# Moving work across four seams of a Macaron layer: count, fallback, first norm and last batch

## The chip, the cores and the metric

One core of a Trainium2 chip runs the whole program. It has five engines that run their own instruction streams and wait for one another through semaphores: TensorE (PE: matmuls and transposes), VectorE (DVE), ScalarE (ACT), GpSimd (POOL) and SyncE (SP, which only issues DMAs here). The metric is device time of one execution in microseconds (us). The time before is 628.9 us, the median of three runs (626.2 to 629.75).

## The reference, cut to what matters

The input x has 8 batches of 512 tokens of width 128. Three sublayers follow one another, each behind a layer norm:

```python
x = x + 0.5 * ffn(layernorm(x))     # mixture of experts
x = x + attn(layernorm(x))          # gated recurrence along the 512 tokens of a batch
x = x + 0.5 * ffn(layernorm(x))     # the same experts, same weights

# ffn
logits = x_flat @ Wr.T                       # router, 8 experts
topk_scores, topk_experts = top_k(softmax(logits), 2)    # normalised over the two
cap = 1280                                   # 1.25 * (4096 * 2 / 8)
y_fb = gelu(x_flat @ fw1 + fb1) @ fw2 + fb2  # fallback expert
for e in range(8):                           # in order of the tokens
    # the first 1280 tokens that chose e (and have not overflowed before) get
    # weight * (gelu(x @ W1[e] + b1[e]) @ W2[e] + b2[e]) added
    # a later one overflows: its result becomes y_fb, and no later expert takes it

# attn: up projection to two halves, a causal convolution of 4 taps and silu give act;
# three 2x2-block gates of act; a scan along the tokens gives the last state h_t[-1]
h = (h_t[:, -1:, :] + skip * act) * silu(z)
out = h @ w_down.T + b_down
```

## The kernel before

Every engine runs the same five stages: route (first), experts (first), recurrence, route (second), experts (second), and at the end the result is added to x and stored. x lies in SBUF as `x_res`, 32 tiles of 128 tokens; a batch is four tiles.

**Route.** For each batch b, VectorE makes the statistics (`stats`, L781, through `norm_stats`, L741) and from ScalarE's square root (`deviation`, L572) the scale (`scale`, L789); ScalarE normalises (`normalise`, L577) four tiles; TensorE transposes them (`turn`, L1083); ScalarE copies the columns to SBUF (`columns`, L591); TensorE multiplies by the router (`router`, L1090). VectorE picks the two best experts for batches 0 to 2 (`pick`, L792), then for 3 to 5, then for 6 and 7. The first ten tiles (`SURE`) can't overflow, so their slots are made early: `count_sure` (L1098) counts with three matmuls, VectorE makes `sure`, and GpSimd starts to scatter the normalised rows to `slot_rows` in DRAM (`scatter_slots`, L470, an indirect DMA for each tile and choice). In TensorE's order, `count_sure` stands behind `turn` of batch 6. When all logits are there, VectorE and TensorE make the slots of all tiles, expert by expert if any expert has over 1280 tokens (L862). `back` holds each token's slots, `fill` how many tiles must have landed before each sweep of the experts can be loaded, and `need` how many groups must be stored before a batch can be fetched.

**Experts.** Each expert has 1280 slots, worked in groups of 256: five sweeps over eight experts, 40 groups (`NG`). SyncE loads group n (L398) once group n − 4 is finished and, at the first of a sweep, enough tiles have landed. TensorE's loop (L1169) has `turn(n + 2)`, `up(n + 1)` (12 matmuls in split precision) and `down(n)` (16 matmuls). VectorE's loop (L950) has `take_x(n + 2)` and `take_y(n)`, ScalarE's (L621) four GELUs, the store of group n − 1, and for each group that has landed an increment of `progress`. Behind the loop stands the fallback (L959, L1180, L640, L403): each engine loads the number of overflowed tokens into a register, and for each 256 of them under an `If` runs one group with the fallback expert, one engine after another. When it has been stored ScalarE increments `progress` once more, so 41 stands for everything. GpSimd fetches the two rows of each token of a batch (`rows_for_norm`, `rows_for_out`, eight indirect DMAs each) as soon as `progress` has reached that batch's `need`.

**Between the expert stage and the recurrence.** `take(b)` (L978) adds the fetched rows to x and makes the statistics for the recurrence's norm. Of the eight, those of batches 0 and 1 stand inside the expert loop behind groups 36 and 38 (`EARLY`, L39). After the loop ScalarE loads a table with log and exp, makes the deviations (L696), normalises batch 0 and copies its columns; VectorE makes the scale (`scale_x`, L988); TensorE transposes.

**Recurrence.** For batch b TensorE does the convolution and projection (`head`, L1206) and the gates (L1223), ScalarE the activations with three table loads a batch, VectorE `totals`, `candidates` and, one batch behind, `recur` (L1017: a reciprocal by one Newton step, forget and drive terms, two scans, the mix). `down_proj` (L1235) is two batches behind, `add_out` (L1044) adds its result. After the loop come `recur(7)`, `add_out(6)` and the second routing, in which `add_out(7)` stands ahead of the statistics of batch 7.

**End.** VectorE adds the fetched rows of each batch to x (L1069) and SyncE stores it.

Of the kernel before, what the change touches and what calls it, by code (L numbers as in the profile page):

```python
# [38 lines left out]
EARLY = (NG - 4, NG - 2)  # L39
# [37 lines left out]
def macaron(nc, x, par, rows, w_ffn, w_up, w_down, out):  # L77
    ctx = ExitStack()
    with ctx:
# [76 lines left out]
        group_of = sb("group_of", [P, B, E])  # L156
        need_f = sb("need_f", [P, B])
# [49 lines left out]
        xgT_fb = act[2][:, 1, 0:GS]  # L207
        back_rows = [rows_of(h, TB) for v in (act[0], act[1], zs[0], zs[1], sig_f, sig_h, *sig_i) for h in halves(v)]
# [55 lines left out]
        class MoeSems:  # L264
            def __init__(self, m):
# [23 lines left out]
                self.fb_y = s("fb_y")  # L289

# [70 lines left out]
        def _(sp):  # L361
# [23 lines left out]
            def moe_stage(m):  # L385
                q = moe[m]
                sp.wait_ge(fill_ready, m + 1)
                for n in range(NG):
                    if n % E == 0:
                        tiles = sp.value_load(fill[m][0:1, n // E:n // E + 1], min_val=1, max_val=NT)  # L390
                        sp.wait_ge(landed, tiles + m * NT)
                        sp.sem_inc(held, 1)
# [6 lines left out]
                sp.wait_ge(landed, (m + 1) * NT)  # L399
                sp.wait_ge(fb_known, m + 1)  # L400
                count = sp.value_load(fb_count[m][0:1, 0:1], min_val=0, max_val=FB_SLOTS)

                def fb_group(g, u):  # L403
                    if not isinstance(g, int):
                        sp.wait_ge(q.fb_turned, g)
                    sp.dma_start(xg_fb[u], slots_of(slot_rows, FB_TILE0 * P + g * GS, GS)).then_inc(q.fb_loaded[u], 16)
                    sp.sem_inc(held, 1)
                fallback(sp, count, fb_group)

# [158 lines left out]
        def _(ac):  # L568
# [18 lines left out]
            def route_stage(m):  # L587
# [19 lines left out]

            def moe_stage(m):
# [3 lines left out]
                def store_y(n):  # L612
                    e, tile = group(n)
                    ac.wait_ge(q.y_ready, n + 1)
                    ac.dma_start(slots_of(slot_rows, tile * P, GS), y_sb[n % 2]).then_inc(q.y_stored[n % 2], 16)

                def stored(n):
                    ac.wait_ge(q.y_stored[n % 2], (n // 2 + 1) * 16)
                    ac.sem_inc(progress, 1)

                for n in range(NG):  # L621
# [8 lines left out]
                    if n >= 1:  # L630
                        store_y(n - 1)
                    if n >= 2:
                        stored(n - 2)
                store_y(NG - 1)
                stored(NG - 2)
                stored(NG - 1)
                ac.wait_ge(fb_known, m + 1)
                ac.wait_ge(q.down_done, NG)
                count = ac.value_load(fb_count[m][0:1, 0:1], min_val=0, max_val=FB_SLOTS)
                def fb_group(g, u):  # L640
                    for c in range(NI):
                        if c % 2 == 0:
                            ac.wait_ge(q.fb_up, g * NI + c + 2)
                        ac.activation(hT[0][:, c, :], ps_h[0][c], ACT.Gelu,
                                      bias=p_sb[:, C_B1 + E * NI + c:C_B1 + E * NI + c + 1]).then_inc(q.fb_gelu, 1)
                    ac.wait_ge(q.fb_y, g + 1 + 1)
                    ac.dma_start(slots_of(slot_rows, FB_TILE0 * P + g * GS, GS), y_sb[0]).then_inc(q.y_stored[0], 16)
                    ac.wait_ge(q.y_stored[0], g * 16 + 16 * NG // 2 + 16)
                    hold()
                fallback(ac, count, fb_group)  # L650
                ac.sem_inc(progress, 1)

# [72 lines left out]
        def _(dv):  # L725
# [49 lines left out]

            def route_stage(m):
# [4 lines left out]
                def stats(b):  # L781
                    if m == 1 and b == B - 1:
                        add_out(b)
                        dv.wait_ge(a_x2, B)
                    if m == 0 and b % 2 == 0:
                        dv.wait_ge(x_in[b // 2], 16)
                    norm_stats(q.norm, b, b % 2)

                def scale(b):  # L789
                    norm_scale(q.norm, b, b % 2)  # L790
# [24 lines left out]
                if m == 1:  # L815
                    dv.wait_ge(a_x2, B - 1)
                stats(0)
                stats(1)
                scale(0)
                stats(2)  # L820
                scale(1)
                stats(3)
                scale(2)
                stats(4)
                scale(3)
                stats(5)
                scale(4)
# [470 lines left out]
```

## Time and profile before

| what | value |
|---|---|
| median of the runs | 628.9 us |
| profiled execution: its own time, its span | 629.85 us, 628.1 us |
| mean granted TensorE clock | 0.904 of 2.4 GHz |
| busy: PE, PEld (weight loads) | 481.6 us (77%), 403.2 us (64%) |
| busy: DVE, ACT, POOL | 331.2 us (53%), 292.7 us (47%), 265.5 us (42%) |
| first expert load, first convolution | 61.8 us, 222.2 us |
| second routing's first statistics, second expert stage's first load | 374.4 us, 432.3 us |
| last fetch, last store to the output issued | 621.3 us, 624.9 us |

The span lies within the profiled execution's own time, from the first to the last instruction. A line of the timeline gives the start in the span, the duration, the engine, the line of the kernel, the operation with what it writes and reads, and in brackets how long that engine had stood idle and what released it ("issue": nothing that the profile shows). Several instructions in a row stand on one line with their count, and the duration is then from the first to the last. A "q" behind an engine means its queue of DMA issues. The granted clock is a share of 2.4 GHz: 0.50 is 1.2 GHz.

### The profile page before, as it was taken

What the parts mean: (1) busy time and instruction counts of PE and PEld (TensorE: products, weight loads), DVE (VectorE), ACT (ScalarE), POOL (GpSimd) and SP (SyncE); (2) the same over time, 40 slices, a digit from 0 to 9 for tenths busy, and PEclk for the clock granted to TensorE, in tenths of its full rate; (3) what the DMA queues carried; (4) which work ended last, traced back from release to release, by engine and by line L of the source; (5) the groups of instructions that cost most, each with busy time, mean ns of one, the idle gap of its engine ahead of it and who ended that gap; (6) DMA issues with size and microseconds to landing.
All of it is one profiled execution on the core that took longest, in us unless ns stands there. A gap on an engine that the chain in (4) does not pass through costs nothing.

```text
span 628.1 us, 9553 instructions
## 1 busy us (share of the span) xinstructions
PE 481.6 (77%) x3142; PEld 403.2 (64%) x3142; DVE 331.2 (53%) x978; ACT 292.7 (47%) x609; POOL 265.5 (42%) x306
## 2 busy tenths in 40 slices
PE   1750999999998399999999827613979999999610
PEld 0740899999998344554444427512979999999510
DVE  5555553333335307999999886566313333332183
ACT  3630344444443248888888727400525354444200
POOL 3047777676001713444300000277776444440344
PEclk9999999999999879999999976555979999999775
DMA  9993344435232200111000000012324343432243
GB/s 271 288 361 125 106 126 125 120 89 128 71 85 64 77 14 21 30 32 28 26 1 0 1 0 1 16 52 84 110 94 133 102 118 99 122 102 86 58 116 94
DMA packets 77363, 56.15 MB, mean 89 GB/s; under 512 B 7424, under 2 KB 70784, under 8 KB 77184
## 3 DMA queue, kind: packets, MB, share of 16 engines
q1 hardware_dynamic: 46816, 27.96, 15.2%
q0 software_dynamic: 8192, 16.79, 9.0%
q10 hardware_dynamic: 22304, 10.75, 5.7%
q8 instruction: 27, 0.44, 0.3%
q14 instruction: 24, 0.20, 0.1%
HBM read 27.56 MB, written 27.92 MB: 88 GB/s over the span
## 4 chain that ended last, share of the span: by engine, by line
PE 47%; DVE 22%; POOL 10%; DMA 10%; issue 8%; ACT 3%; POOLq 0%; ACTq 0%; DVEq 0%; SPq 0%
PE bank L1162 18%; POOL slot_rows L490 7%; PE bank L1151 5%; PE bank L1152 5%; PE bank L1153 5%; DMA total<-slot_rows 3%; DVE x_res L975 3%; PE bank L1213 3%; PE bank L1138 3%; DVE scan L1032 2%; DVE stats L744 2%; DMA slot_rows<-xn,sure 2%; DMA seed<-slot_rows 2%; POOL sig_i L506 2%; PE bank L1231 2%
## 5 line engine op out<-in xcount | busy, mean ns | idle before, releaser
L940 DVE TENSOR_TENSOR y_rot<-bank,r_sb 128x256 f32<-128x256 f32 x80 | 33.9, 424 | 170.9 <-PE bank L1162 170.9
L628 ACT ACTIVATE fgt<-bank,p_sb 128x256 f32<-128x256 f32 x160 | 63.0, 475 | 119.4 <-PE bank L1153 119.4
L506 POOL DMA_INDIRECT yg<-slot_rows,back x64 | 63.9, 999 | 108.6 <-DVE x_res L975 89.2
L628 ACT ACTIVATE cand<-bank,p_sb 128x256 f32<-128x256 f32 x160 | 63.0, 475 | 80.1 <-PE bank L1153 80.0
L1151 PE MATMUL bank<-x_hi,w_hi 128*128 128x256 f32 x320 | 98.5, 308 | 2.4 <-DVE x_lo L920 2.3
L490 POOL DMA_INDIRECT slot_rows<-xn,sure x40 | 39.3, 983 | 140.2 <-DVE sure L841 127.8
L1152 PE MATMUL bank<-x_lo,w_hi 128*128 128x256 f32 x320 | 91.3, 285 | 0.0
L1153 PE MATMUL bank<-x_hi,w_lo 128*128 128x256 f32 x320 | 91.2, 285 | 0.0
L1162 PE MATMUL bank<-w_two,fgt 128*128 128x128 f32 x640 | 79.3, 278 | 0.0
L1162 PE MATMUL bank<-w_two,cand 128*128 128x128 f32 x640 | 77.9, 275 | 0.0
L1162 PEld LDWEIGHTS bank<-w_two,fgt 128*128 128x128 f32 x640 | 76.3, 195 | 0.0
L1162 PEld LDWEIGHTS bank<-w_two,cand 128*128 128x128 f32 x640 | 74.8, 192 | 0.0
L1151 PEld LDWEIGHTS bank<-x_hi,w_hi 128*128 128x128 f32 x320 | 62.4, 195 | 3.3 <-DVE x_lo L920 2.6
L1152 PEld LDWEIGHTS bank<-x_lo,w_hi 128*128 128x128 f32 x320 | 63.0, 197 | 0.0
L1153 PEld LDWEIGHTS bank<-x_hi,w_lo 128*128 128x128 f32 x320 | 62.2, 194 | 0.0
L1213 PE MATMUL bank<-xnT,conv_up 128*128 128x512 f32 x128 | 60.8, 621 | 0.7 <-ACT xnT L655 0.7
L1231 PE MATMUL bank<-act,gate_w 128*128 128x512 f32 x96 | 43.9, 593 | 0.1
L1213 PEld LDWEIGHTS bank<-xnT,conv_up 128*128 128x128 f32 x128 | 24.6, 198 | 29.1 <-issue 28.0
L918 DVE CAST x_hi<-bank 128x256 fp32r<-128x256 f32 x80 | 33.3, 416 | 18.8 <-PE bank L1138 18.5
L1138 PE MATMUL bank<-ident,total 128*128 128x128 f32 x80 | 17.7, 306 | 28.9 <-DMA total<-slot_rows 28.6
L920 DVE TENSOR_TENSOR x_lo<-bank,x_hi 128x256 fp32r<-128x256 f32 x80 | 33.9, 424 | 2.7
L1231 PEld LDWEIGHTS bank<-act,gate_w 128*128 128x128 f32 x96 | 17.6, 190 | 20.1 <-issue 17.3
(215 smaller groups left out, 823.8 us busy)
## 6 DMA issues: line engine op xcount, KB each, us to landing
slot_rows<-y_rot ACTq DMA_DIRECT2D x82, 128.0 KB, 2.7
slot_rows<-zeros SPq DMA_DIRECT2D x2, 2560.0 KB, 16.0
total<-slot_rows SPq DMA_DIRECT2D x40, 128.0 KB, 2.3
seed<-slot_rows SPq DMA_DIRECT2D x40, 128.0 KB, 2.3
x_res<-x SPq DMA_DIRECT2D x4, 512.0 KB, 6.2
w_two<-w_ffn SPq DMA_DIRECT2D x8, 256.0 KB, 9.8
out<-x_res SPq DMA_DIRECT2D x8, 256.0 KB, 2.4
slot_rows<-zeros SPq DMA_DIRECT2D x1, 1408.0 KB, 15.6
```

The source lines that it names most:

```text
L490: po.indirect_dma_start(out=slot_rows, out_offset=bass.IndirectOffsetOnAxis(ap=idx[:, i:i + 1], axis=0), in_=xn_all[i // TB][:, i % TB, :] ...
L506: po.indirect_dma_start(out=dst[:, t, :], out_offset=None, in_=slot_rows[0:NST * P, :], in_offset=bass.IndirectOffsetOnAxis(ap=back[:, k, ...
L628: ac.activation(hT[s][:, c, :], ps_h[s][c], ACT.Gelu, bias=p_sb[:, C_B1 + e * NI + c:C_B1 + e * NI + c + 1]).then_inc(q.gelu_done, 1)
L920: return dv.tensor_tensor(lo, x, hi, ALU.subtract)
L940: dv.tensor_tensor(y_sb[s], ps_y[s], b2[:, e * D:(e + 1) * D].unsqueeze(1).to_broadcast([P, GT, D]), ALU.add).then_inc(q.y_ready, 1)
L1138: ins = pe.transpose(ps_x[s][:, t * P:(t + 1) * P], xg[u][:, t, :], ident[:])
L1151: pe.matmul(ps_h[s][c], hi, x_hi[s][:], start=True, stop=False)
L1152: pe.matmul(ps_h[s][c], hi, x_lo[s][:], start=False, stop=False)
L1153: pe.matmul(ps_h[s][c], lo, x_hi[s][:], start=False, stop=True).then_inc(q.up_done, 1)
L1162: ins = pe.matmul(ps_y[s][:, t, :], hT[s][:, c, t * P:(t + 1) * P], w_two[e][:, c * D:(c + 1) * D], start=(c == 0), stop=(c == NI - 1))
L1213: pe.matmul(ps_c[c][:], conv_up[:, k, c * P:(c + 1) * P], xnT[s][:, k:k + S], start=(k == 0), stop=False)
L1231: pe.matmul(dst[:], gate_w[:, j, c, :], act[b % NACT][:, c, :], start=True, stop=True).then_inc(a_gate, 1)
```

## The change

- **Count forward.** In both routings `count_sure` stands behind `turn` of batch 4. VectorE makes the statistics of batches 0 to 4 and the scales of 0 to 3 ahead of the first pick; the rest come later than before. ScalarE normalises a batch before it reads the next deviation.
- **Fallback in the last sweep.** TensorE runs it ahead of group 32's part of its loop, VectorE behind `take_y(31)`, ScalarE behind GELU 32; SyncE loads its rows between groups 33 and 34. It uses the odd group's buffers and has a y buffer (`y_fb`, in `act[2]`) and a semaphore of its own. Its increment of `progress` comes between those of groups 31 and 32, so `need` is one higher for a group in the last sweep (two more instructions in `finish_route`).
- **First recurrent norm in the last sweep.** `EARLY` is now groups 34 and 36. In the first stage ScalarE makes both deviations behind group 37 and normalises batch 0 behind group 38, VectorE scales behind group 37, TensorE transposes ahead of `down(39)`; ScalarE copies the columns ahead of the last store.
- **Last batch interleaved.** `recur` is cut into `invert`, `terms`, `scans` and `mix`; for batch 7 the second routing's statistics 0 to 4 and scales 0 to 3 stand between them, `down_proj(7)` behind TensorE's `turn` 3 and `router` 2 of the routing, and `add_out(7)` behind the first count.
- In the second expert stage the results of batches 0 and 1 are added behind groups 34 and 36 (`join_out`).

```diff
-EARLY = (NG - 4, NG - 2)
+LAST = NG - E
+EARLY = (LAST + 2, LAST + 4)
...
+        y_fb = rows_of(act[2][:, 1, GS:2 * GS], GT)
...
                 for n in range(NG):
+                    if n == LAST + 2:
+                        sp.wait_ge(landed, (m + 1) * NT)
+                        sp.wait_ge(fb_known, m + 1)
+                        count = sp.value_load(fb_count[m][0:1, 0:1], min_val=0, max_val=FB_SLOTS)
+                        fallback(sp, count, fb_group)
...
                 for b in range(B):
+                    normalise(q.norm, b, xn_all[b])
                     if b + 1 < B:
                         deviation(q.norm, b + 1, (b + 1) % 2)
-                    normalise(q.norm, b, xn_all[b])
...
+                    if n == LAST:
+                        ac.wait_ge(fb_known, m + 1)
+                        count = ac.value_load(fb_count[m][0:1, 0:1], min_val=0, max_val=FB_SLOTS)
+                        fallback(ac, count, fb_group)
+                    if n == LAST + 1:
+                        ac.sem_inc(progress, 1)
+                    if m == 0 and n == NG - 3:
+                        ac.preload_act_table_set("natural_log_exp_and_others")
+                        deviations(0)
+                        deviations(1)
+                        ac.preload_act_table_set("gelu_and_others")
+                    if m == 0 and n == NG - 2:
+                        normalise(a_norm, 0, xn[0])
+                if m:
+                    last_rows(m)
...
             moe_stage(0)
+            columns(0)
+            last_rows(0)
             ac.wait_ge(bias_made, NC_ * KSZ)
-            ac.preload_act_table_set("natural_log_exp_and_others")
-            deviations(0)
-            normalise(a_norm, 0, xn[0])
-            deviations(1)
-            columns(0)
...
                 dv.wait_ge(q.logit, 2 + 3)
                 pick(0, 0, first)
-                scale(5)
+                route_scale(m, 4)
+                route_stats(m, 5)
                 pick(1, 0, first)
...
-                stats(7)
-                scale(6)
+                if m:
+                    add_out(B - 1)
+                route_scale(m, 5)
+                route_stats(m, 6)
                 dv.wait_ge(sure_counted, m + 1)
                 slots(sure_slot, ps_sure, SURE)
                 dv.tensor_copy(sure[:], sure_slot[:]).then_inc(sure_ready, 1)
-                scale(7)
+                route_scale(m, 6)
+                route_stats(m, 7)
+                route_scale(m, 7)
...
+                step(dv.tensor_scalar(used_last[:], used[:], float(GPE), None, ALU.is_ge))
+                step(dv.tensor_tensor(group_of[:], group_of[:], used_last[:], ALU.add))
...
+                    if n == LAST - 1:
+                        dv.wait_ge(fb_known, m + 1)
+                        count = dv.value_load(fb_count[m][0:1, 0:1], min_val=0, max_val=FB_SLOTS)
+                        fallback(dv, count, fb_group)
                     if m == 0 and n in EARLY:
                         take(EARLY.index(n))
+                    if m and n in EARLY:
+                        join_out(EARLY.index(n))
+                    if m == 0 and n == NG - 3:
+                        scale_x(0)
...
+                if b == B - 1:
+                    route_stats(1, 0)
                 totals(b)
...
-            recur(B - 1)
+            route_stats(1, 1)
             add_out(B - 2)
+            invert(B - 1)
+            route_scale(1, 0)
+            route_stats(1, 2)
+            route_scale(1, 1)
+            terms(B - 1)
+            route_stats(1, 3)
+            route_scale(1, 2)
+            scans(B - 1)
+            route_scale(1, 3)
+            route_stats(1, 4)
+            mix(B - 1)
...
-                    if b == 6:
+                    if m and b == 3:
+                        down_proj(B - 1)
+                    if b == 4:
                         count_sure()
...
                 for n in range(NG):
+                    if n == LAST:
+                        pe.wait_ge(wfb_in, 16)
+                        pe.wait_ge(fb_known, m + 1)
+                        pe.wait_ge(q.y_ready, LAST - 1)
+                        count = pe.value_load(fb_count[m][0:1, 0:1], min_val=0, max_val=FB_SLOTS)
+                        fallback(pe, count, fb_group)
                     if n + 2 < NG:
                         turn(n + 2)
                     if n + 1 < NG:
                         up(n + 1)
+                    if m == 0 and n == NG - 1:
+                        turn_x(0)
                     down(n)
```

The fallback blocks and the work on the first norm that stood behind the loops are gone from there, and `down_proj(7)` from behind the recurrence's loop.

## Rows read from the trace of the kernel before

**Rows 1.** The chain that ended last, by engine, whole span.
```profile
PE 47%; DVE 22%; POOL 10%; DMA 10%; issue 8%; ACT 3%; POOLq 0%; ACTq 0%; DVEq 0%; SPq 0%
```

**Rows 2.** Timeline of the first routing: start, duration, engine, line; idle before in brackets.
```profile
34.19 0.24 DVE L811 TENSOR_TENSOR r_b<-oh,bank 128x80 f32<-128x80 f32 x1 [5.02 <-PE bank L1102]
...
61.78 1.94 SPq L398 DMA_DIRECT2D total<-slot_rows  x4
```

**Rows 3.** The chain in order of time, first routing: start, duration, what.
```profile
59.39 2.26 DMA slot_rows<-xn,sure
```

**Rows 4.** Timeline, end of the first expert stage to the first convolution.
```profile
196.73 1.57 ACT L628 ACTIVATE cand<-bank,p_sb 128x256 f32<-128x256 f32 x4 [1.81 <-PE bank L1153]
...
203.17 0.38 DVE L749 BATCH_NORM_AGGREGATE mv<-stats 128x2 f32<-128x6 f32 x4 [0.50 <-DVE stats L744]
...
204.37 0.19 PEld L1151 LDWEIGHTS bank<-x_hi,w_hi 128*128 128x128 f32 x1 [2.17 <-DVE x_lo L920]
...
207.63 1.95 PE L1162 MATMUL bank<-w_two,cand 128*128 128x128 f32 x16
...
215.65 1.28 ACT L706 ACT_TABLE_LOAD   x1 [8.65 <-issue]
...
222.17 6.40 PE L1213 MATMUL bank<-xnT,conv_up 128*128 128x512 f32 x8 [0.69 <-ACT xnT L655]
...
228.55 3.68 PE L1213 MATMUL bank<-xnT,conv_up 128*128 128x512 f32 x8
```

**Rows 5.** Timeline, last recurrent batch and second routing.
```profile
359.22 1.23 DVE L1015 TENSOR_TENSOR total<-sig_f,sig_i 128x1024 f32<-128x1024 f32 x1 [1.80 <-ACT sig_i L684]
...
363.72 1.23 DVE L1021 TENSOR_TENSOR ninp<-total,seed 128x1024 f32<-128x1024 f32 x1 [1.48 <-ACT seed L694]
...
374.43 0.87 DVE L744 BATCH_NORM_STATS2 stats<-x_res 128x6 f32<-128x128 f32 x4
...
377.81 1.65 ACT L583 ACTIVATE xn<-x_res,nbias,rstd 128x128 f32<-128x128 f32 x4
...
381.24 1.12 PE L1087 MATMUL bank<-ident,xn 128*128 128x128 f32 x4 [1.07 <-ACT xn L583]
...
382.14 1.72 PE L1094 MATMUL bank<-p_sb,xnT 128*128 128x8 f32 x8
...
388.80 0.26 DVE L796 TENSOR_REDUCE wk<-bank 128x12 f32<-128x96 f32 x1 [2.91 <-PE bank L1094]
...
408.46 0.23 DVE L796 TENSOR_REDUCE wk<-bank 128x8 f32<-128x64 f32 x1 [2.47 <-PE bank L1094]
...
428.68 0.96 POOL L490 DMA_INDIRECT slot_rows<-xn,back  x1 [0.64 <-DVE back L883]
...
432.33 1.92 SPq L398 DMA_DIRECT2D total<-slot_rows  x4
```

**Rows 6.** Timeline of the end: GpSimd's fetches and the fallback.
```profile
579.35 0.95 POOL L506 DMA_INDIRECT sig_h<-slot_rows,back  x1 [17.74 <-ACTq L619]
...
584.06 0.41 PE L1184 MATMUL bank<-ident,act 128*128 128x128 f32 x2 [1.49 <-issue]
...
598.97 0.42 DVE L965 TENSOR_TENSOR y_rot<-bank,r_sb 128x256 f32<-128x256 f32 x1 [5.07 <-PE bank L1192]
...
602.34 0.95 POOL L506 DMA_INDIRECT sig_i<-slot_rows,back  x1 [13.29 <-ACTq L651]
...
621.31 0.94 POOL L506 DMA_INDIRECT sig_i<-slot_rows,back  x1 [0.30 <-issue]
```

**Rows 7.** Stretches: us, busy time of PE, PEld, DVE, ACT, POOL, then PEclk, DMA.
```profile
588.00:592.60 4.60, 3.78 (x16) 3.49 (x16) 0.08 (x1) 0.65 (x2) 0.95 (x1) 0.50 0.10 29
...
595.00:599.40 4.40, 3.00 (x21) 2.36 (x19) 0.43 (x2) 1.68 (x4) 0.00 (x0) 1.00 0.02 4
```

**Rows 8.** Timeline, VectorE behind its two loads of the overflow count.
```profile
49.11 0.18 DVE L873 TENSOR_SCALAR over<-live 128x32 f32<-128x32 bf16 x1 [1.69 <-issue]
...
414.72 0.17 DVE L864 TENSOR_TENSOR elig<-match_e,live 128x32 bf16<-128x32 bf16 x1 [0.76 <-DVE n_over L857]
```

More of the change, by code:

```diff
@@ L398, in moe_stage @@
                     sp.dma_start(xg[n % XG], slots_of(slot_rows, tile * P, GS)).then_inc(loaded[n % XG], 16)
[L399 to L408, printed above, removed]
             for m in range(2):
@@ L610, in moe_stage, with fb_group @@
                 ac.preload_act_table_set("gelu_and_others")
[L612 to L619, printed above, removed]
+                def fb_group(g, u):
+                    for c in range(NI):
+                        if c % 2 == 0:
+                            ac.wait_ge(q.fb_up, g * NI + c + 2)
+                        ac.activation(hT[1][:, c, :], ps_h[1][c], ACT.Gelu,
+                                      bias=p_sb[:, C_B1 + E * NI + c:C_B1 + E * NI + c + 1]).then_inc(q.fb_gelu, 1)
+                    ac.wait_ge(q.fb_y, g + 1)
+                    ac.dma_start(slots_of(slot_rows, FB_TILE0 * P + g * GS, GS), y_fb).then_inc(q.fb_stored, 16)
+                    ac.wait_ge(q.fb_stored, g * 16 + 16)
+                    hold()
                 for n in range(NG):
@@ L630, in moe_stage @@
                     if n >= 1:
-                        store_y(n - 1)
+                        store_y(m, n - 1)
                     if n >= 2:
[L633 to L651, printed above, removed]
+                        stored(m, n - 2)
+                    if n == LAST:
[3 more added lines that the diff above has]
+                    if n == LAST + 1:
+                        ac.sem_inc(progress, 1)
+                    if m == 0 and n == NG - 3:
[7 more added lines that the diff above has]
+                    last_rows(m)
             def columns(b):
@@ L976, in add_rows, with join_out @@
                 return ins
+            def join_out(b):
+                for k in range(TOP_K):
+                    dv.wait_ge(yg_in[b % 2][k], landed_by(1, b))
+                    if k:
+                        dv.wait_ge(join_step, B + b + 1)
+                    add_rows(back_rows[b * TOP_K + k], k, b).then_inc(joined if k else join_step, 1)
             def take(b):
@@ L1050, in _ @@
             conv_biases()
+            route_stats(0, 0)
+            route_stats(0, 1)
+            for b in range(4):
+                route_scale(0, b)
+                if b + 2 < 5:
+                    route_stats(0, b + 2)
             route_stage(0)
             moe_stage(0)
-            scale_x(0)
             for b in range(B):
@@ L1191, in fb_group, with turn_x @@
                         for c in range(NI):
-                            ins = pe.matmul(ps_y[0][:, t, :], hT[0][:, c, t * P:(t + 1) * P],
+                            ins = pe.matmul(ps_y[0][:, t, :], hT[1][:, c, t * P:(t + 1) * P],
                                             w_fb[:, I + c * D:I + (c + 1) * D], start=(c == 0), stop=(c == NI - 1))
                     ins.then_inc(q.fb_down, 1)
-                fallback(pe, count, fb_group)
-            def turn(b):
+                    pe.wait_ge(q.fb_y, g + 1)
+                turn(0)
+                turn(1)
+                up(0)
+                for n in range(NG):
+                    if n == LAST:
[4 more added lines that the diff above has]
+                        fallback(pe, count, fb_group)
+                    if n + 2 < NG:
+                        turn(n + 2)
+                    if n + 1 < NG:
+                        up(n + 1)
+                    if m == 0 and n == NG - 1:
+                        turn_x(0)
+                    down(n)
+            def turn_x(b):
                 s = b % 2
@@ L1252, in _ @@
             pe.wait_ge(bias_made, NC_ * KSZ + NC_)
-            turn(0)
             for b in range(B):
@@ L1257, in _ @@
             down_proj(B - 2)
-            down_proj(B - 1)
             route_stage(1)
```

111 lines of the change are left out of this document (50 added, 61 removed).

## Prediction

> **What bounds the kernel now.** I read the chain of waits first, by engine: TensorE 47% of the span, VectorE 22%, GpSimd and the DMAs 10% each [rows 1]. No one engine bounds it: the reader is to see a row of stages, each with its own limit, and between them seams where one engine works and the others stand. So I went on with the timeline of each seam, in order.
>
> First routing: VectorE waits 5.02 us for the counting matmuls before it can make the first slots [rows 2]. The first expert load (61.78) leaves 0.13 us after a scatter has landed (59.39 + 2.26 = 61.65) [rows 2, 3]: scatters set this start. First expert stage to recurrence: in steady state ScalarE's four GELUs take 1.57 and it then waits 1.81, so a group costs 3.4 and TensorE sets the pace; the last `down` starts at 207.63, and the first convolution only at 222.17, after a table load that ScalarE reached with 8.65 us of idle time behind it [rows 4]. Recurrence to second routing: VectorE's chain of the last batch begins at 363.72 and the first statistics at 374.43; the first top-2 pick starts at 388.80, the last at 408.46, both waiting for TensorE's router; GpSimd's later scatters wait for `back`, and the first load leaves at 432.33 [rows 5]. End: batch 5 is fetched from 579.35, released by a stored group; batch 6 only from 602.34, released by the increment behind the fallback; from there 16 fetches run back to back to 621.31, 1.265 each [rows 6]. In that fallback TensorE's granted clock is 0.50 (1.2 GHz) for one stretch and 1.00 (2.4 GHz) in the next [rows 7].
>
> **Step 1, count forward (first routing).** The count moves from behind `turn` 6 to behind `turn` 4, two batches earlier; VectorE does one more scale and one more statistics ahead of the slots, and ScalarE now normalises before it reads the next deviation, which puts the third router some 0.7 later. Walking the new order with the durations of the same steps in the second routing (statistics 0.87, normalise 1.65, turn 1.12, router 1.72 [rows 5]), the slots come 2.7 earlier; the wait of 5.02 is the upper end, and 0 the lower, if the early scatters only queue in the start-up DMA traffic. As the first load is bound by a scatter, what is gained passes on. I take **−2.0**.
>
> **Step 2, first expert stage to recurrence.** What is put into the last sweep: (a) no token overflows in this stage (counts worked out from the reference's inputs: fullest expert 1172 of 1280), so TensorE, VectorE and ScalarE each load the count and skip three bodies before group 34 is transposed. TensorE's price has no row. The nearest: VectorE took 1.69 to load a count and skip one body, 0.76 to load it and enter [rows 8]. Three skips at most 1.69 + 2 × 0.93 = 3.6; at least 0, if TensorE's sequencer reads ahead of its array. I take 1.5, by the one skip. (b) `take` moves from groups 36 and 38 to 34 and 36. One `take` held VectorE until 203.55 and made TensorE wait 2.17 for the next split [rows 4]; before, only the first did that, now both do: 1.5 + 2.17 = 3.67. (c) ScalarE gets two table loads (1.28 each) and four small activations in group 37. The second pair of those waits for the second `take`: 203.55 + 3.67 = 207.2; plus 0.6 and a load of 1.28 gives 209.1. Then GELU 38 (1.57) to 210.7, a store and the normalise (1.65) to 212.85, GELU 39 to 214.4. So the last `down` starts at 214.45 instead of 207.63 and ends near 216.25 (1.8 a group). But everything that stood between it and the convolution is then done, for ScalarE copies the columns during that `down`: the convolution starts at 216.25 instead of 222.17, **−5.9**. (d) The first eight convolution matmuls took 6.40 before, after 10 us of idle TensorE, and the next eight 3.68 [rows 4]. With TensorE working until then I expect them at the faster pace: −2.7. ScalarE stands behind its last store meanwhile (y at 216.7, landing some 2, table load 1.28: 220.0) and is ready as the convolution ends (219.9), so this passes on; VectorE had 18 us of idle time here. Step: **−8.6**; −5.9 if the clock has dropped, and (a) moves it between −10.1 and −3.8.
>
> The Trainium skill (ScalarE: Activation LUTs, What ACT_TABLE_LOAD costs) states 1.28 us for a load and about 1.38 more for a drain, and speaks against (c). The row at 215.65 has the 1.28; the drain does not show in it. By the page the second load would hold GELU 38 about 1.4 longer, and the sum below would be 617.0 instead of 615.6.
>
> The recurrence itself keeps its order until its last batch.
>
> **Step 3, last batch and second routing.** Statistics of batch 0 go where VectorE waited 1.80 for the sigmoids, those of batch 1 where it waited 1.48 for the seeds [rows 5]: free. `add_out` 6 (0.7), three statistics (0.87 with 0.4 of aggregation and waits, 1.3) and four scales (0.4) go between the recurrence's steps, on the path: 0.6 + 3 × 1.3 + 4 × 0.4 = 6.1, and 0.7 where scale 1 waits for ScalarE. The recurrence so ends near 380.7 instead of 373.8. In exchange the routing is ready: scales 0 to 3 come at about 368, 371, 374.5 and 377, normalise 3 ends at 378.9, turn 3 and router 2 at 381.8, so the first pick starts at 381.9 instead of 388.80, −6.9. `down_proj` 7 (some 3.8 at the half clock) now stands on TensorE before turn 4; it lies beside the pick (1.75) and scale 4 and normalise 4 (2.1), which end at 385.8, as it does. Behind it the four remaining turn-and-router pairs follow the scales; the last router ends at 401.4 instead of 408.4 and the last pick moves by 7.0. Early slots start the scatters about 10 earlier, but the eleventh pair still waits for `back` [rows 5], which follows the last pick: −7.0 for the first load too. The two instructions added to `finish_route` (0.2 each) lie in VectorE's wait for that load. Step: **−7.0**, between −5.5 (each scale meets ScalarE late) and −8.5.
>
> **Step 4, fallback in the last sweep of the second stage.** Here 340 tokens overflow (experts 3 and 4, worked out from the inputs), so two groups run. Before, it took TensorE 1.49 + (599.39 − 584.06) = 16.8 at the end [rows 6]. The same chain (transpose, copy, `up`, GELU, `down`, add, one engine after another) now stands in front of group 34, so nothing overlaps it either: F = 16.8, or 14.3 if it all ran at the pace of its second group, or 19 if the clock drops behind it too. Two joins (eight adds each, without the statistics of a `take`) add about 0.4 each, 0 to 1.3. Who waits: the fetch needs. Batch 5 needs group 36, batches 6 and 7 everything. Before, batch 5 was fetched while the fallback ran. Now group 36 is behind it: 579.35 + 16.8 + 0.4 = 596.6, eight fetches of 1.265 end at 606.7, and batch 6 starts there instead of at 602.34: **+4.3**. (The last group is stored near 603, so GpSimd is late, not the increment.) The earlier joins gain nothing, as VectorE waited for fetches at the end anyway. Ends: F = 14.3 gives +1.6, F = 19 with both joins +7.
>
> **Sum.** −2.0 − 8.6 − 7.0 + 4.3 = −13.3. The profiled execution took 629.85 (span 628.1 and 1.75 around it), 0.95 above the median of the runs, 628.9; I carry the difference to the median: **615.6**.
>
> **Rivals.** *Half clock and dear branches.* The convolution starts at 1.2 GHz (+2.7) and the skips cost their upper end (+2.1), or the clock drops behind the fallback (+2.2): 618.3 to 622.6. For it: the drop at 588 followed only 1.5 us of idle TensorE [rows 6, 7]; against it: the second fallback group, with gaps too, ran at 1.00. The Trainium skill (Runtime: NRT & Kernel Launch, Instruction fetch mechanics) says that a taken branch to outside the fetched window stalls for a fetch; the 1.69 against 0.76 of [rows 8] agrees in sign. *Cheap fallback.* Inline, with warm TensorE, it takes 14.3 and the skips nothing: −2.7 − 1.5 gives 611.4. For it: its first `down` at half clock had no need to. *It does not reach the end.* If the scales in the last batch each wait for ScalarE and the recurrence stretches until the pick is no earlier, step 3 gives 0: 622.6. Against it: only one such wait comes out of the walk. *Slower: half clock after the fallback.* The eight groups behind it would cost 3.4 more each if TensorE stays at 1.2 GHz there: +27, 643. It decides from five groups on (17 against 13.3). For it, [rows 7] show that the clock falls in just this work; against it, it came back within it.
>
> **How the numbers follow.** Forecast (612.5 to 618.5 as its own range) 0.45; half clock, dear branches or no step 3 gain 0.28; cheap fallback 0.15; the gains and the later batch 5 cancel to within 0.5% (3.1 us, about what a measurement of this kernel can tell) 0.06; slower 0.06. Best ends together: −2.7 − 10.1 − 8.5 + 1.6 = −19.7, 609.2; the second case reaches 622.6. Range 609 to 623. Faster 0.88, same 0.06, slower 0.06.
>
> **What would show it.** Right: first convolution matmuls about 8 (6 + 2) earlier, at 3.6 for eight; VectorE's first pick before the recurrence's last `down_proj`; GpSimd with no idle time between batch 5 and 6. Wrong: idle time ahead of batch 6 would mean the last store, not the fetches, sets the end; TensorE at 0.50 in groups 34 to 39; a wait of several us at ScalarE's second table load. If the gap between last `down` and convolution is not gone, step 2 falls.

## The result and the profile after

The changed kernel takes 604.94 us, median of four runs (602.78 to 607.25), against 627.55 for the kernel before in the same comparison: ratio 0.9642, interval [0.958, 0.9703]. Two later comparisons gave 0.9692 [0.9661, 0.9723] and 0.9639 [0.9597, 0.9681]. One run of the last kernel below took 690.47, at a mean granted clock of 0.741 where that kernel's others have 0.928 or 0.929, and its ratio leaves it out. The forecast of 615.6 had the direction, but its range ended at 609: the change gives 19 to 23, not 13.3.

The chain of waits by engine, kernel after; TensorE's share has grown from 47% to 51% [rows 1], and the DMAs' has halved:

```profile
PE 51%; DVE 22%; POOL 9%; issue 8%; DMA 5%; ACT 3%; POOLq 0%; DVEq 0%; SPq 0%; ACTq 0%
```

Timeline of the kernel after, first routing and end of the first expert stage (start, duration, engine, line; idle before in brackets):

```profile
33.31 1.15 POOL L495 DMA_INDIRECT slot_rows<-xn,sure  x1 [26.90 <-DVE sure L845]
58.54 1.96 SPq L414 DMA_DIRECT2D total<-slot_rows  x4
...
175.97 0.42 DVE L947 TENSOR_TENSOR y_rot<-bank,r_sb 128x256 f32<-128x256 f32 x1 [2.16 <-PE bank L1210]
179.59 0.42 DVE L947 TENSOR_TENSOR y_rot<-bank,r_sb 128x256 f32<-128x256 f32 x1 [1.41 <-PE bank L1210]
183.42 0.42 DVE L947 TENSOR_TENSOR y_rot<-bank,r_sb 128x256 f32<-128x256 f32 x1 [2.29 <-PE bank L1210]
186.84 0.43 DVE L947 TENSOR_TENSOR y_rot<-bank,r_sb 128x256 f32<-128x256 f32 x1 [2.21 <-PE bank L1210]
191.67 0.41 DVE L947 TENSOR_TENSOR y_rot<-bank,r_sb 128x256 f32<-128x256 f32 x1
191.81 0.39 PE L1199 MATMUL bank<-x_hi,w_hi 128*128 128x256 f32 x1 [1.41 <-DVE x_lo L927]
195.29 0.42 DVE L947 TENSOR_TENSOR y_rot<-bank,r_sb 128x256 f32<-128x256 f32 x1 [2.41 <-PE bank L1210]
196.24 1.28 ACT L662 ACT_TABLE_LOAD   x1 [1.79 <-DVE y_rot L947]
197.54 0.30 ACT L717 ACTIVATE y<-mv,eps 128x4 f32<-128x4 f32 x1
199.46 0.30 ACT L717 ACTIVATE y<-mv,eps 128x4 f32<-128x4 f32 x1 [1.39 <-DVE mv L764]
200.01 1.28 ACT L665 ACT_TABLE_LOAD   x1
200.12 0.41 DVE L947 TENSOR_TENSOR y_rot<-bank,r_sb 128x256 f32<-128x256 f32 x1
201.31 0.47 ACT L649 ACTIVATE fgt<-bank,p_sb 128x256 f32<-128x256 f32 x1
206.00 2.02 PE L1210 MATMUL bank<-w_two,cand 128*128 128x128 f32 x16 [0.52 <-ACT cand L649]
207.86 3.60 PE L1264 MATMUL bank<-xnT,conv_up 128*128 128x512 f32 x8
```

The seven `y_rot` rows are VectorE's additions that end groups 31 to 37; two groups normally lie 3.4 apart. The convolution (207.86) now starts 1.86 behind the start of the last `down`; before it was 14.54 [rows 4]. Its first eight matmuls take 3.60 instead of 6.40.

Second routing, kernel after (same columns, answering to [rows 5]):

```profile
342.12 1.23 DVE L1035 TENSOR_TENSOR total<-sig_f,sig_i 128x1024 f32<-128x1024 f32 x1 [0.49 <-ACT sig_i L702]
361.36 1.29 DVE L1068 TENSOR_TENSOR act<-act,zs 128x512 f32<-128x512 f32 x2
363.74 0.26 DVE L811 TENSOR_REDUCE wk<-bank 128x12 f32<-128x96 f32 x1 [1.09 <-PE bank L1140]
382.25 0.23 DVE L811 TENSOR_REDUCE wk<-bank 128x8 f32<-128x64 f32 x1 [0.39 <-PE bank L1140]
402.31 0.97 POOL L495 DMA_INDIRECT slot_rows<-xn,back  x1 [2.54 <-DVE back L889]
```

The first pick starts 1.1 behind the end of the mix (361.36 + 1.29); that is what the interleaving was to do. End, kernel after (answering to [rows 6]):

```profile
534.55 0.42 DVE L956 TENSOR_TENSOR act<-bank,r_sb 128x256 f32<-128x256 f32 x1 [5.07 <-PE bank L1225]
541.34 0.42 DVE L956 TENSOR_TENSOR act<-bank,r_sb 128x256 f32<-128x256 f32 x1 [5.07 <-PE bank L1225]
546.15 0.42 DVE L947 TENSOR_TENSOR y_rot<-bank,r_sb 128x256 f32<-128x256 f32 x1 [2.28 <-PE bank L1210]
...
565.13 0.95 POOL L511 DMA_INDIRECT sig_h<-slot_rows,back  x1 [33.05 <-ACTq L620]
575.23 0.95 POOL L511 DMA_INDIRECT sig_i<-slot_rows,back  x1 [0.30 <-issue]
594.09 0.94 POOL L511 DMA_INDIRECT sig_i<-slot_rows,back  x1 [0.30 <-issue]
```

Batch 5 is fetched late (565.13) and batch 6 follows with no idle time. Cutting the span at seven such instructions, in all profiles of the two kernels (the later ones come from the experiments), shows where the time went and how far each stretch varies by itself:

| stretch (us) | before, 2 profiles | after, 3 profiles | difference of means | predicted |
|---|---|---|---|---|
| start to first expert load | 61.8, 61.7 | 58.5, 58.0, 58.0 | −3.6 | −2.0 |
| to the addition of group 31 | 120.3, 119.2 | 117.4, 119.2, 120.9 | −0.6 | 0 |
| to the first convolution | 40.1, 40.3 | 31.9, 32.3, 31.6 | −8.3 | −5.9 |
| to the last totals | 137.1, 137.0 | 134.3, 134.3, 134.3 | −2.8 | −2.7 |
| to the second stage's first load | 73.1, 73.1 | 63.8, 63.9, 63.8 | −9.3 | −7.0 |
| to the addition of group 6 | 38.1, 36.2 | 34.8, 36.1, 36.2 | −1.4 | 0 |
| to the fetch of batch 6 | 131.9, 130.3 | 134.5, 134.0, 134.9 | +3.3 | +4.3 |
| to the end | 25.8, 26.0 | 25.7, 25.6, 25.6 | −0.3 | 0 |

The sum of the differences is −23. The first pair of profiles alone (628.1 and 600.9) would give −27.2, with −2.8 in the second row and −3.3 in the sixth, where the means have −0.6 and −1.4; in these two rows equal kernels differ by up to 3.5 and 1.9.

### The profile page after: what moved, and what is told of

It is laid out like the page before. It is cut to its first block, busy times and chain, and to the rows that moved or that the text cites. A ratio compares the mean times of both kernels' runs of the same rounds, so it can differ in the third digit from the quotient of the medians.

```text
span 600.9 us, 9546 instructions
## 1 busy us (share of the span) xinstructions
PE 473.7 (79%) x3135; PEld 397.9 (66%) x3142; DVE 331.1 (55%) x982; ACT 294.4 (49%) x610; POOL 265.1 (44%) x306
## 4 chain that ended last, share of the span: by engine, by line
PE 51%; DVE 22%; POOL 9%; issue 8%; DMA 5%; ACT 3%; POOLq 0%; DVEq 0%; SPq 0%; ACTq 0%
PE bank L1210 21%; POOL slot_rows L495 6%; PE bank L1199 6%; PE bank L1200 6%; PE bank L1201 6%; DVE x_res L988 3%; PE bank L1186 3%; DMA total<-slot_rows 2%; PE bank L1264 2%; DVE stats L759 2%; POOL sig_i L511 2%; DVE scan L1055 2%; PE bank L1282 2%; DMA seed<-slot_rows 2%; ACT xn L588 1%
## 5 line engine op out<-in xcount | busy, mean ns | idle before, releaser
L511 POOL DMA_INDIRECT yg<-slot_rows,back x64 | 63.9, 998 | 96.1 <-DVE x_res L988 76.7
L1210 PE MATMUL bank<-w_two,fgt 128*128 128x128 f32 x640 | 78.0, 275 | 1.1 <-ACT fgt L649 1.1
L1210 PEld LDWEIGHTS bank<-w_two,fgt 128*128 128x128 f32 x640 | 74.8, 192 | 1.3 <-issue 1.3
L1264 PE MATMUL bank<-xnT,conv_up 128*128 128x512 f32 x128 | 58.0, 597 | 0.0
L1186 PE MATMUL bank<-ident,total 128*128 128x128 f32 x80 | 17.5, 304 | 25.8 <-DMA total<-slot_rows 24.6
```

Source lines behind the costliest of these rows:

```text
L511: po.indirect_dma_start(out=dst[:, t, :], out_offset=None, in_=slot_rows[0:NST * P, :], in_offset=bass.IndirectOffsetOnAxis(ap=back[:, k, ...
L1186: ins = pe.transpose(ps_x[s][:, t * P:(t + 1) * P], xg[u][:, t, :], ident[:])
L1210: ins = pe.matmul(ps_y[s][:, t, :], hT[s][:, c, t * P:(t + 1) * P], w_two[e][:, c * D:(c + 1) * D], start=(c == 0), stop=(c == NI - 1))
L1264: pe.matmul(ps_c[c][:], conv_up[:, k, c * P:(c + 1) * P], xnT[s][:, k:k + S], start=(k == 0), stop=False)
```

## Experiments

Each kernel is the changed one but for the edit shown. Differences of stretches are read from the profiles, with the cuts of the table.

**The same kernel again, twice.**

> The changed kernel once more, beside the others of this call. Its four runs so far lie in two pairs, 602.8 and 603.2, 606.7 and 607.3. Theory (a wait for loads in the second expert stage decides whether TensorE's clock drops): two levels some 4 us apart again, and a profile near 606 shows granted clock 0.50 at the ninth group's load, one near 603 does not. Rival (plain scatter of DMA times): values spread evenly between 602 and 608, and the first expert stage's length moves with them.

> The changed kernel a third time, as the measure for the two others of this call: between 603 and 608, 0.965 to 0.97 of the kernel before. No theory hangs on it but this: its profile's stages agree with the two profiles so far outside the waits for loads (first convolution 31.9 to 32.3 behind group 31's addition, second stage's first load 63.85 behind the last totals).

Measured: 606.41 (603.43 to 607.98) and 605.12 (603.61 to 607.4). The runs spread evenly, not in two levels, and the stretch to group 31 moves by 3.5 over equal code. That is what the rival said. But the theory's mechanism is there too. This is TensorE's wait for group 8's load in the second stage, in the timeline of the first profile of after:

```profile
437.08 0.44 PE L1186 MATMUL bank<-ident,total 128*128 128x128 f32 x2 [2.73 <-DMA total<-slot_rows]
```

and a stretch behind it (us, busy time of PE, PEld, DVE, ACT, POOL, then PEclk, DMA):

```profile
438.00:440.00 2.00, 2.00 (x20) 2.00 (x20) 0.42 (x1) 1.57 (x4) 1.69 (x2) 1.00 0.20 66
```

The same wait in the timeline of its repeat, and the stretch behind it:

```profile
438.53 0.69 PE L1186 MATMUL bank<-ident,total 128*128 128x128 f32 x2 [3.73 <-DMA total<-slot_rows]
```
```profile
439.00:441.00 2.00, 2.00 (x12) 2.00 (x11) 0.85 (x2) 0.40 (x2) 1.39 (x3) 0.50 0.10 33
```

Behind 2.73 of idle time the granted clock stayed at 1.00 (2.4 GHz), behind 3.73 it was 0.50 (1.2 GHz). Groups 5 and 6 lie 6.34 apart in the one and 8.76 in the other. In the first, group 0 had come 1.1 later (11.41 behind the stage's first load, against 10.31), so from that load to group 6 the two differ by 1.3 and to group 14 by 1.6. This place is one source of the spread among several.

**The kernel before again.**

> The kernel before, profiled once more. Theory (its first profile lay at the slow end: 629.85 against a median of 625.4 in the later comparison): a span 3 to 5 shorter, and the same stages, so that the difference lies where TensorE waits: the loads of the first expert stage (109.0 from the first to the 32nd group), the ninth group's load in the second (10.70 between two groups, with the clock at 0.50) or the fallback's first group (at 0.50). Rival: 628 with the same waits, and the runs differ elsewhere.

Measured: 625.44 in one run, span 623.7. The theory holds: 1.0 less in the stretch to group 31, 1.8 less between groups 5 and 6 (8.89 instead of 10.70), and 2.5 less in the fallback; the groups between took 0.9 longer. The first profile's last group addition, from which its fallback is counted:

```profile
582.61 0.42 DVE L940 TENSOR_TENSOR y_rot<-bank,r_sb 128x256 f32<-128x256 f32 x1 [1.36 <-PE bank L1162]
```

This is the fallback of the second profile in the timeline, with the same 1.49 of idle time ahead as in [rows 6], and a stretch in the first `down`:

```profile
581.92 0.41 PE L1184 MATMUL bank<-ident,act 128*128 128x128 f32 x2 [1.49 <-issue]
585.77 2.05 PE L1192 MATMUL bank<-w_fb,fgt 128*128 128x128 f32 x16 [0.93 <-ACT fgt L644]
...
594.30 0.42 DVE L965 TENSOR_TENSOR y_rot<-bank,r_sb 128x256 f32<-128x256 f32 x1 [5.07 <-PE bank L1192]
```
```profile
586.00:588.00 2.00, 1.82 (x16) 1.62 (x15) 0.15 (x1) 0.00 (x0) 0.89 (x1) 1.00 0.22 66
```

The clock is 1.00 where [rows 7] have 0.50 for the same matmuls. From the last group's addition (580.47) to the fallback's last it takes 13.83, in the first profile 16.36 (598.97 − 582.61).

**Fallback of the second stage at another place.** First kernel:

```diff
+FB_AT = (LAST, LAST + 6)        # second stage: ahead of group 38
...
-                    if n == LAST:
+                    if n == FB_AT[m]:
...
-                step(dv.tensor_scalar(used_last[:], used[:], float(GPE), None, ALU.is_ge))
+                step(dv.tensor_scalar(used_last[:], group_of[:], float(FB_AT[m] + E), None, ALU.is_ge))
```

The second has `FB_AT = (LAST, NG)`: behind the loop, as before.

> The second stage's fallback ahead of group 38 instead of 32. Theory: batch 5 is held back only by the fallback in front of its group, so its fetches start some 14.4 earlier (near 551), are done near 561, and batch 6 then starts when the last group has landed, 2.7 behind its addition at 568.8: 571.5 instead of 575.2, so 3.7 less than the changed kernel. Rival (the fallback costs more there: TensorE at 0.50 in it, as at the end of the kernel before, or the fetches slow the loads and stores): the last group comes 2.4 or more later, and 0 to 1.5 less is left.

> The second stage's fallback behind the loop again, everything else as changed. Theory (the place of the fallback is worth nearly nothing; what it gives is its own pace): batch 5 again starts while the last groups run, the fallback runs at 0.50 in its first group and takes 16.8, batch 6 starts 19.7 behind the last group's addition (554.4): 574.1 instead of 575.2, so within 1.5 of the changed kernel. Prediction's step 4 as it was sized: 4.3 faster than the changed kernel. Rival (the inline place is what gives the cheap fallback and more): 3 or more slower.

Measured: 602.78 (0.9631 [0.9601, 0.9661]) and 603.0 (0.9635 [0.9603, 0.9666]), beside 606.41 for the changed kernel. GpSimd's fetches of batches 5 and 6 in the first of them, and between them the last group's addition:

```profile
551.82 0.94 POOL L518 DMA_INDIRECT sig_h<-slot_rows,back  x1 [18.48 <-ACTq L627]
569.59 0.42 DVE L960 TENSOR_TENSOR y_rot<-bank,r_sb 128x256 f32<-128x256 f32 x1 [1.46 <-PE bank L1223]
572.71 0.94 POOL L518 DMA_INDIRECT sig_i<-slot_rows,back  x1 [11.21 <-ACTq L627]
```

Batch 5 starts 13 to 18 earlier than in the three profiles of the changed kernel, and batch 6 waits for the last store (569.59 to 572.71). From group 6 to batch 6 it takes 130.39, 3.6 less than the 133.97 of the changed kernel's repeat in the same comparison, as the theory said. Behind the loop it is 131.19, 2.8 less: nearer to the prediction's 4.3 than to the theory's 1.1, since that fallback too ran at 1.00 (13.59 long). The place in front of group 32 therefore costs about 3, and the cheap pace is not owed to it.

**Count behind `turn` 6 again.**

```diff
+                route_stats(m, 5)
+                route_scale(m, 4)
+                route_stats(m, 6)
                 dv.wait_ge(q.logit, 2 + 3)
                 pick(0, 0, first)
-                route_scale(m, 4)
-                route_stats(m, 5)
+                route_scale(m, 5)
                 pick(1, 0, first)
...
-                    if b == 4:
+                    if b == 6:
                         count_sure()
```

> The count behind the turn of batch 6 in both routings, with VectorE's and ScalarE's order of before around it. Theory: first load of the first stage 3.2 later; the waits of TensorE for loads in that stage come back with it, 2.6 (they depend on how the loads fall into the scatters); second routing: slots 6 later, the scatters behind them 3.7 later, first load 3.7 later: 7 to 9.5 slower than the changed kernel. Prediction's size: 2.0 in the first routing and nothing in the second: 2 slower. Rival (the load waits are chance): 3.2 in the first stage with waits of 0.2 in all.

Measured: 609.62 (0.9752 [0.9723, 0.978]), 3.2 slower, more than the prediction's 2 and less than the theory's 7 to 9.5. Against the repeat, the profile gives 3.2 to the first load (61.14 against 57.98) and 2.4 in the second routing (66.23 from last totals to first load instead of 63.85), so 5.5 in the two stretches. Of this 1.8 came back by group 6 of the second stage, where the clock did not fall in this profile; the rest of the way to the 3.2 of the medians is within what equal kernels differ by. No load waits came back beyond their spread (120.53 to group 31), so that part of the theory falls. VectorE and ScalarE in the second routing:

```profile
382.06 0.24 DVE L826 TENSOR_TENSOR r_b<-oh,bank 128x80 f32<-128x80 f32 x1 [4.70 <-PE bank L1148]
383.77 0.49 ACT L588 ACTIVATE drive<-x_res,nbias,rstd 128x128 f32<-128x128 f32 x1 [4.16 <-DVE nbias L773]
```

VectorE waits 4.70 for the count, and the scale of batch 7 is queued behind that wait; so ScalarE stands 4.16 before it can normalise the last batch, and the last router and the last pick come late. Counted from the last totals, the second pick is only 0.16 later than in the repeat (36.11 against 35.95), the last one 2.25 (42.38 against 40.13). The edit puts back VectorE's and ScalarE's order along with the count, so the 2.4 is what both give together.

**Last batch not interleaved.**

```diff
-            route_stats(1, 1)
-            add_out(B - 2)
-            invert(B - 1)
...
-            mix(B - 1)
+            recur(B - 1)
+            add_out(B - 2)
+            route_stats(1, 0)
...
             down_proj(B - 2)
+            down_proj(B - 1)
```

> The last recurrent batch and the second routing one behind the other again (statistics and scales 0 to 4 behind the recurrence, its last projection ahead of the routing), the count forward kept. Theory: the 9.3 from the last totals to the second stage's first load are 7 from the interleaving, as predicted, and 2.4 from the count: here the stretch takes 70.8 instead of 63.85, and the kernel is 7 slower. Rival (all 9.3 is the interleaving, the count only hides behind it): 73.1, 9.3 slower.

Measured: 612.64 (0.9741 [0.97, 0.9782]). The stretch from the last totals to the second stage's first load takes 72.51, 8.7 more than the changed kernel's: between theory and rival. With the kernel above there are all four combinations: neither 73.1, count alone 72.5, interleaving alone 66.2, both 63.8. The interleaving alone gives 6.9, the count alone 0.6, and together they give 9.3: once the interleaving is in, the wait for the count is on the path to the last pick.

**First norm behind the expert stage again.**

```diff
-                    if m == 0 and n == NG - 3:
-                        ac.preload_act_table_set("natural_log_exp_and_others")
-                        deviations(0)
...
+            ac.preload_act_table_set("natural_log_exp_and_others")
+            deviations(0)
+            normalise(a_norm, 0, xn[0])
```

> The first recurrent norm behind the first expert stage again, its two additions behind groups 36 and 38, everything else as changed. Theory: the stretch from group 31's addition to the first convolution goes from 32 to 39.5 and the first eight convolution matmuls from 3.6 to 6.4: 10.4 slower. Prediction's terms (4.3 gained by the order, 2.7 by the clock, the price of the skips unchanged, 2.2 of the stall for the second addition paid): 10.1. Rival (VectorE and ScalarE have slack in the recurrence's first batch): the last totals move by 5 or less.

Measured: 614.91 (0.9786 [0.9748, 0.9823]). The convolution starts 39.53 behind group 31's addition, and from that addition to the last totals it takes 176.97 instead of 166.2 (mean of three), so 10.8 more. This fits the theory (10.4) and the prediction's terms (10.1), which hardly differ here; the recurrence absorbs nothing.

**The additions in pieces.**

```diff
-                    if m == 0 and n in EARLY:
-                        take(EARLY.index(n))
+                    if m == 0 and LAST - 4 <= n < LAST + 3 and n != LAST - 1:
+                        take_part(*divmod(n - LAST + 4, 4))    # k = 0, k = 1, statistics
```

> The changed kernel with the additions of batches 0 and 1 in the first stage cut into three pieces each, behind groups 28 to 30 and 32 to 34, so that no piece holds VectorE longer than about 1.4. Theory (each addition in one piece costs TensorE 1.6, both together 3.3, and ScalarE's two table loads 2.5 by themselves): the stretch from group 31's addition to the first convolution goes from 32 to 28.9, and the kernel is 3 faster. Rival (ScalarE's deviations wait for the second addition anyway, so its loads hide it): only the first addition's 1.6 comes back. Second rival (pieces of 1.2 to 1.4 still hold up the next group's split): nothing.

Measured: 602.52 (0.9591 [0.955, 0.9632]) beside 605.12; 29.02 to the convolution, 2.6 to 3.3 less. The first three pieces cost nothing ahead of that stretch either: groups 28 to 31 lie 3.4 apart. So the first theory holds: the additions cost 3, and ScalarE's loads do not hide them. The edit cuts the additions and moves them forward at once; which of the two saves the time is not shown.

**Work ahead of group 8's transpose.**

```diff
+                    late = m == 1 and n + 2 == E
-                    if n + 2 < NG:
+                    if n + 2 < NG and not late:
                         turn(n + 2)
...
                     down(n)
+                    if late:
+                        turn(n + 2)
```

> In the second expert stage TensorE does the up matmuls of group 7 and the down matmuls of group 6 before the transpose of group 8 instead of behind it, VectorE's parts likewise, so that TensorE works while it waits for that group's load. Theory (idle time there lets the clock fall to 0.50 in some runs, which makes the two levels of the changed kernel): the clock stays at 1.00, group 8's addition comes 1.3 earlier than in the profile without a fall and 4 than in those with one; median 602 to 604, and the runs lie closer together. Rival (the levels come from load waits in the first stage): 1.3 faster and the same spread.

Measured: 602.44 (599.24 to 603.52; 0.9594 [0.9557, 0.963]), against 604.94 to 606.41 for the changed kernel in its three comparisons. TensorE no longer stands there, and its clock stays:

```profile
434.00:436.00 2.00, 2.00 (x21) 2.00 (x20) 0.00 (x0) 1.33 (x4) 1.39 (x3) 1.00 0.57 157
```

From group 0's addition to group 14's it takes 48.9, against 50.8 in the profile without a fall of the clock and 53.5 in the one with it. But the runs lie 4.3 apart as before: the spread has other sources.

**All three at once.**

> Three things at once: the fallback of the second stage ahead of group 38, groups 7 and 6 worked on before the transpose of group 8 in the second stage, and the two additions in pieces. Theory (the three lie in different stretches and the fetches at the end follow the last store): 3.6, 1.3 to 4 and 3 less than the changed kernel: 596 to 598. Rival (what is gained before the last fetches is given back because they start at the last store in any case): the fallback's 3.6 shrinks to 2 or less, 599 to 601.

Measured: 596.9 (596.05 without the run of 690.47), 0.9511 [0.9466, 0.9557], beside 605.12 and 0.9639 for the changed kernel: 8 to 9 better, as the theory had it. This beats both kernels.

## Why the prediction fell short

The mechanisms were right in kind, one coupling was missed, and nearly every gain was taken too small. By the table, steps 1, 2 and 3 gained 1.6, 2.4 and 2.3 more than forecast, step 4 cost 1.0 less, and 2.3 lie in stretches that the forecast left at 0, within what equal kernels differ by there.

*Step 1.* In the first routing the scatters start 3.07 earlier (33.31 against 36.38, the row below from the kernel before) where the walk gave 2.7.

```profile
36.38 1.16 POOL L490 DMA_INDIRECT slot_rows<-xn,sure  x1 [29.96 <-DVE sure L841]
```

I then took 2.0, allowing for scatters that only queue in the start-up traffic. They don't: the first load moved by 3.2 to 3.8. That is past the 2.7 that went into the sum of best ends, though the step itself had named 5.02 as its upper end.

*Step 3.* The sentence that failed is the one that lets the last pick move "by 7.0" and gives the count no part in the second routing. The last pick moved by 9.1 and the first load behind it by 9.3. The interleaving is worth 6.9 by itself, as walked. The count, with the order around it, adds 2.4, because the scale of batch 7 was queued behind VectorE's wait for it. I had priced who waits for the slots, not what stands behind the waiting instruction.

*Step 2.* The order of events is as written: both additions now hold up TensorE, ScalarE's second deviations wait (1.39) for the second one, and the last `down` moves. From group 31's addition to it the profile has 30.03 (206.00 − 175.97) against 25.60 before (207.63 − 182.03): +4.4, not +6.8. Group 31's addition in the kernel before, and a wait of TensorE's in the kernel after:

```profile
182.03 0.42 DVE L940 TENSOR_TENSOR y_rot<-bank,r_sb 128x256 f32<-128x256 f32 x1 [2.28 <-PE bank L1162]
```
```profile
179.77 0.44 PE L1186 MATMUL bank<-ident,total 128*128 128x128 f32 x2 [0.22 <-DMA total<-slot_rows]
```

(a) The skipped bodies: the additions of groups 32 and 33 lie 3.62 and 3.83 behind the one ahead, 0.2 and 0.4 over the usual 3.4. That is 0.65, not 1.5, and 0.22 of it is the wait shown, for a load; in the eleven profiles of the changed kernel and its variants it comes to between 0.1 and 1.1, so what the skips alone cost stays open and may be near nothing. (b) The two additions in the loop cost about 1.6 each (4.83, then 3.62, and 4.83 for the next), 3.3 together; the one that the kernel before paid cost 2.0 in the same count (5.19 and 3.59 behind group 36). So the change adds 1.3 here, not 2.17. (c) The rest, ScalarE's part, is 2.5 instead of 3.2. (d) 2.8 from the convolution's first matmuls, as written. The wait of 2.17 that I took from the row at 204.37 was one weight load's; the group's own delay is what counts.

The Trainium skill (ScalarE: Activation LUTs, What ACT_TABLE_LOAD costs) has a drain of about 1.38 with each switch of the table. Here the first activation starts 0.02 behind each load's end (197.54, 201.31), and the second load 0.02 behind the activation ahead of it: the 1.28 shows, the drain does not, and 617.0 falls with it. The Trainium skill (Runtime: NRT & Kernel Launch, Instruction fetch mechanics) names a stall where a taken branch leaves the window already fetched. No run here shows it by itself: the 0.65 at the three skips has a load's wait in it.

*Step 4.* It cost 3.3 instead of 4.3. Batch 5 came late and batch 6 followed without idle time, as written, and undoing the move gave 2.8 to 3.6. F is 14.4 instead of 16.8 (17.84 from group 31's addition to group 32's, less the usual 3.4), but that is no saving by the place: the 16.8 was read from an execution in which the clock happened to fall, and in its second profile the kernel before did the same work 2.5 quicker. With 14.4 the step's own sum gives +1.9 (for 14.3 the prediction has +1.6, its terms give +1.8); against the profile that it was read from, the three profiles after have +2.0 to +2.9, and the mean of +3.3 also holds the second profile of before, 1.7 shorter in this stretch.

*Rivals.* Half clock in the convolution and behind the fallback: neither came (3.60 for its first eight matmuls; behind the second stage's fallback groups 33 to 35 lie 3.4 apart), nor did dear skips. Step 3 did reach the end. The cheap fallback had the pace, but 611.4 was still too slow.

The range's low end, 609.2, summed the best ends of steps that I had each bounded too tightly. Step 1 (−3.6 against −2.7), step 2 (−11.0 unrounded, against −10.1) and step 3 with the count (−9.3 against −8.5) lie 2.6 beyond them together, while step 4 (+3.3 against +1.6) is 1.7 worse. The other 2.3, in stretches that the sum left at 0, is no merit of the change as far as the repeats show: the waits for loads alone are 3 wide between equal kernels and were in no term. The time before itself was 1.35 lower in the comparison (627.55) than the 628.9 that I started from.

## What to carry to other kernels

Price a moved wait by what is queued behind it on its engine, not only by who waits for its result; and ask of two edits in one stretch what each is worth once the other is in. Before a step's cost is taken from one execution, see whether the row depends on a clock or a DMA that another execution would show otherwise. Work that must stand in front of something should stand behind whatever else is waiting to start: the fallback two groups before the end instead of eight was worth 3, and behind the loop nearly as much.

## What the runs showed of the hardware

- TensorE's granted clock after its idle wait for group 8's load in the second stage, by idle time: 2.49, 2.72 and 2.73 us left it at 1.00; 2.97, 3.36, 3.40, 3.73, 3.90, 3.96, 3.97 and 4.26 were followed by 0.50, each in one of the eleven profiles that have this wait. In the kernel before's fallback the same idle time of 1.49 was followed by 0.50 in one execution and by 1.00 in the other; why is open.
- The stretch from the first load to group 31 took from 117.4 to 121.4 in eleven profiles of the changed kernel and its variants. The stretch from the first convolution to the last totals, in which no group is loaded, repeated within 0.05 (134.23 to 134.28 in the ten whose first norm stands in the expert stage).
